# Row maxima of eight attention heads: folded once per head, then two heads at a time, with the key tiles filled by transfers

## The chip, the cores and the metric

The kernel runs on the 8 cores of one Trainium2 chip. Each core takes one of eight graphs (1024 nodes of width 128) and works alone; nothing is exchanged between cores. The metric is the device time in microseconds of the slowest core.

A core has five engines with their own instruction queues: TensorE (PE, matrix products into PSUM), VectorE (DVE), ScalarE (ACT), GpSimd (POOL) and SyncE (SP, which here only starts transfers). Each takes its instructions strictly in order, and waits on semaphores. PSUM is used as four units U0 to U3 of 128 x 1024 float32.

## What is computed

Four graph layers in a row, each after a layer norm and a ReLU, each added to x. Only the third one matters here: attention with eight heads of width 16, with the edge weight as a bias and missing edges masked.

```python
q = (h @ W_q.T).reshape(b, n, H, HD).transpose(0, 2, 1, 3)
k = (h @ W_k.T).reshape(b, n, H, HD).transpose(0, 2, 1, 3)
v = (h @ W_v.T).reshape(b, n, H, HD).transpose(0, 2, 1, 3)
edge_bias = jnp.einsum('bij,h->bhij', edge, W_e[:, 0])
scores = jnp.einsum('bhid,bhjd->bhij', q, k) / math.sqrt(HD) + edge_bias
scores = jnp.where(adj_mask[:, None], scores, -jnp.inf)
attn = jax.nn.softmax(scores, axis=-1)
out = jnp.einsum('bhij,bhjd->bhid', attn, v)
```

The softmax subtracts a value per row and head before the exponential. The kernel obtains it in a stage of its own, the maximum stage, from rough bfloat16 scores, ahead of the score stage that computes the exact scores and their exponentials.

## The kernel before, in words

The rows of a graph are cut into T = 8 tiles t of 128 rows; there are H = 8 heads h.

**Maximum stage (64 tiles, head by head).** For each head PE multiplies a q tile by `kh[h]`, a bfloat16 copy of k in which the 16 partitions of head h are kept and the others are zero (two products of 512 columns, L861). VectorE makes `kh[h]` by multiplying all of k by a 0/1 column (`head_keys`, L1225). `kh[h]` lies in the upper half of adjacency row tile h, so it can be written only once the mask of that tile is made and the exponential over that tile (`adj_sum`) is done. Row tiles 0 and 1 of a head are the *direct* ones: PE stops there, and VectorE adds the mask and takes the maximum in one instruction that reads PSUM (`direct_max`, L1249). For tiles 2 to 7 PE also adds the mask (two more products, L866); ScalarE copies each result to SBUF in bfloat16 (L500), into one of two buffers, `folds[:, h % 2]`, used by heads in turn. VectorE halves these six rows of 1024 in place: steps 0 and 1 (three tiles each, 1024 to 512), step 2 (512 to 256), 3 (to 128), 4 (to 64), all L1241, and a reduction over the last 64 columns (step 5, L1239). ScalarE may begin head h only when step 5 of head h - 2 is done.

**Order and units.** Each head's tiles come in the order 0, 2, 3, 4, 1, 5, 6, 7 (head 0: 0 to 7). From the fourth unit onward the PSUM units rotate, so that, for h of 1 and more, both direct tiles of a head, in places 0 and 4, use U0. PE can fill U0 again only when `direct_max` on it is done. All orders are written out by hand in the blocks of each engine; there is no scheduler. `wait_free`, `wait_full` and `wait_read` wait for a unit to be empty, filled and read.

**Around it.** k and q are split into three bfloat16 parts (`k_bits`, L1212, on VectorE; `q_bits`, L580, on ScalarE), with PE taking each part out of the unit in between (`take_out`, L825). SP writes the parts to DRAM (L384) and reads them back in another layout as `stacks` (L390), which the score stage needs. After heads 3 and 7 `shifts_of` turns the maxima into the row shifts (L1256 to L1259); PE transposes them, ScalarE copies them, SP sends them through DRAM into `stacks`. The first shift row is turned behind head 5.

**Score stage.** 64 tiles: PE forms the exact scores (L706), VectorE adds the bias (L1302), ScalarE takes the exponential (L611), PE multiplies by v (L877). GpSimd makes the bias tiles in `pm`, two buffers, using `m0` (L444 to L450), from the second row tile on only behind `mneg_ready`, the end of the maximum stage.

Of the kernel before, what the change touches and what calls it, by code (L numbers as in the profile page):

```python
# [14 lines left out]
P = 128  # L15
# [9 lines left out]
def graph_layers(nc, x_in, adj_rows, adj_cols, small_in, early_in, late_in, turned_in, out, scratch, shifts, rho_row, sizes):  # L25
# [59 lines left out]

    FOLDS = 6
    fold_order = []
    for h in range(H):
        fold_order += [(h - 1, 1), (h - 1, 2), (h, 0), (h - 1, 3), (h - 1, 4), (h - 1, 5)] if h else [(h, 0)]
    fold_order += [(H - 1, step) for step in range(1, FOLDS)]  # L90
# [34 lines left out]
    with ExitStack() as ctx:  # L125
# [53 lines left out]
        m0 = sb("m0", [P, N])  # L179
# [23 lines left out]
        xin = sb("xin", [P, T, P])  # L203
# [3 lines left out]
        tmpT = sb("tmpT", [P, N])  # L207
# [55 lines left out]
        k_head = sem("k_head")  # L263
        stacked = sem("stacked")
# [59 lines left out]
        def wait_fold(eng, h, step):  # L324
            eng.wait_ge(folded, fold_order.index((h, step)) + 1)
# [42 lines left out]
        def _(sp):  # L368
# [12 lines left out]

            for s in range(2):
# [29 lines left out]
        def _(pool):  # L412
# [54 lines left out]
            for g in range(2):  # L467
                norm(2, g)
            pool.wait_ge(mneg_ready, 2)
# [21 lines left out]
        def _(act):  # L491
# [99 lines left out]
            q_bits(1)  # L591


            for h in range(H):
                if h >= 2:
                    wait_fold(act, h - 2, FOLDS - 1)
                for n, t in enumerate(max_order(h)):
                    if (h, n) == (0, 3):
                        q_bits(2)
                    if t >= DIRECT:  # L600
                        to_sbuf(folds[:, h % 2, t - DIRECT, :], "max", h, t)
                if h == 5:
# [91 lines left out]
        def _(pe):  # L694
# [153 lines left out]
            for h in range(H):  # L848
                pe.wait_ge(k_head, h + 1)
                for n, t in enumerate(max_order(h)):  # L850
                    if (h, n) == (0, 1):
# [3 lines left out]
                    if (h, n) == (0, 3):  # L855
# [12 lines left out]
                if h == 5:  # L868
# [172 lines left out]
        def _(dve):  # L1041
# [210 lines left out]
            def shifts_of(c):  # L1252
                wait_fold(dve, 4 * c + 3, FOLDS - 1)
# [6 lines left out]

            for h in range(H):
                direct_max(h, 0)
                if h:
                    fold(h - 1, 1)
                    fold(h - 1, 2)
                else:
                    k_bits(1)
                direct_max(h, 1)
# [235 lines left out]
```

## Time and profile before

| | us |
|---|---|
| median of 3 runs | 313.13 (312.32 to 313.62) |
| profiled execution, its own time | 313.26 |
| its span, first to last instruction (slowest core, core 1) | 311.5 |
| spans of all cores | 307.7 to 311.5 |

| engine | busy us | share |
|---|---|---|
| PE | 283.8 | 91% |
| DVE | 258.6 | 83% |
| ACT | 224.4 | 72% |
| POOL | 125.1 | 40% |

Stages on core 1: the first product of the maximum stage starts at 66.60 us, the first score instruction on VectorE at 128.66 us, and the score stage runs to about 205 us. The granted TensorE clock is 1.00 in all of these stretches (2.4 GHz, the higher of its two levels). Shares over the whole span say little here, since each stage has another limit; a stage is read from the order of the instructions in it and from what each waited for. Durations of neighbours on an engine overlap a little, so the distance from one start to the next is what counts.

### The profile page before, as it was taken

How to read it: one execution, taken by the hardware profiler on the slowest of the kernel's cores; microseconds unless marked ns; L12 is line 12 of the kernel's file. 1: busy time of each engine (PE TensorE's matmuls, PEld its weight loads, DVE VectorE, ACT ScalarE, POOL GpSimd, SP SyncE). 2: the span in 40 equal slices, each digit the busy share in tenths (PEclk: the TensorE clock that was granted, in tenths of full speed). 3: DMA queues.
4: the chain of work that ended last, by engine and by line, in shares of the span. 5: the costliest groups of instructions: out<-in, count | busy, mean ns of one | idle time of the engine just before them, and what ended most of it. 6: DMA issues, size and time to landing. Idle time of an engine off the chain costs nothing.

```text
span 311.5 us, 4342 instructions; the slowest of 8 cores (307.7 to 311.5 us)
## 1 busy us (share of the span) xinstructions
PE 283.8 (91%) x1582; PEld 156.9 (50%) x1582; DVE 258.6 (83%) x431; ACT 224.4 (72%) x271; POOL 125.1 (40%) x68
## 2 busy tenths in 40 slices
PE   6899999889989899798989998988999999999992
PEld 6355647733434343631111111136643779999992
DVE  1725799887999999999999999977354979999985
ACT  1664748748878888488888888866669766979612
POOL 1591289500000000499998899992670000000000
PEclk9999999999999999999999999999999999999997
DMA  5999700005799000000000000000005300000001
GB/s 158 318 289 342 236 0 0 3 1 202 116 150 138 2 2 2 3 0 2 0 0 3 1 0 3 0 0 0 2 2 142 130 0 2 1 2 0 2 0 67
DMA packets 6872, 18.09 MB, mean 58 GB/s; under 512 B 802, under 2 KB 1346, under 8 KB 6850
## 3 DMA queue, kind: packets, MB, share of 16 engines
q1 hardware_dynamic: 6852, 17.83, 21.7%
q8 instruction: 12, 0.20, 0.3%
q14 instruction: 8, 0.07, 0.1%
HBM read 15.70 MB, written 2.13 MB: 57 GB/s over the span
## 4 chain that ended last, share of the span: by engine, by line
DVE 41%; PE 40%; issue 11%; ACT 3%; DMA 2%; POOL 1%; DVEq 0%; POOLq 0%
PE U L1012 18%; DVE ring L1302 11%; DVE ring L1241 7%; DVE U L1249 6%; PE U L729 5%; DVE adjN L1302 5%; DVE stat L1125 3%; PE U L960 3%; PE U L706 3%; PE U L1008 2%; ACT adjT L623 2%; DMA xin<-x_tiles 2%; POOL stat L425 1%; DVE st L1058 1%; PE U L861 1%
## 5 line engine op out<-in xcount | busy, mean ns | idle before, releaser
L1012 PEld LDWEIGHTS U<-stacks,ring 128*128 128x128 f32 x512 | 57.6, 192 | 1.4 <-issue 1.4
L1012 PE MATMUL U<-stacks,ring 128*128 128x129 f32 x512 | 57.7, 275 | 0.0
L444 POOL TENSOR_SCALAR m<-adjT 128x1024 f32<-128x1024 f32 x8 | 29.1, 3633 | 68.5 <-DVE mneg L1259 67.3
L1302 DVE SCALAR_TENSOR_TENSOR ring<-pm,col,U 128x1024 f32<-128x1024 f32 x44 | 53.0, 1272 | 0.0
L611 ACT ACTIVATE ring<-ring 128x1024 f32<-128x1024 f32 x44 | 46.5, 1057 | 6.5 <-DVE ring L1302 1.2
L500 ACT ACTIVATE ring<-U 128x1024 bf16<-128x1024 f32 x48 | 45.4, 1030 | 7.9 <-DVE mx L1239 5.6
L706 PE MATMUL U<-stacks 97*128 97x512 bf16 x128 | 38.7, 384 | 8.7 <-DVE ring L1302 5.5
L861 PE MATMUL U<-adjN,misc 128*128 128x512 bf16 x128 | 35.9, 379 | 3.8 <-DVE mx L1249 3.0
L729 PE MATMUL U<-adjT,hN 128*128 128x512 f32 x64 | 32.5, 644 | 2.7 <-ACT hN L495 2.7
L706 PEld LDWEIGHTS U<-stacks 97*128 97x128 bf16 x128 | 7.3, 97 | 48.3 <-DVE ring L1302 30.4
L1241 DVE TENSOR_TENSOR ring<-ring 128x1536 bf16<-128x1536 bf16 (+2 forms) x40 | 29.6, 755 | 2.0 <-ACT ring L500 1.4
L866 PE MATMUL U<-adjN,identB 128*128 128x512 bf16 x96 | 28.6, 379 | 0.0
L1302 DVE SCALAR_TENSOR_TENSOR adjN<-pm,col,U 128x1024 f32<-128x1024 f32 x20 | 24.3, 1273 | 0.0
L877 PE MATMUL U<-ring,va 128*32 128x512 f32 x176 | 23.2, 604 | 0.0
L611 ACT ACTIVATE adjN<-adjN 128x1024 f32<-128x1024 f32 x20 | 21.1, 1058 | 2.7 <-DVE adjN L1302 0.3
L861 PEld LDWEIGHTS U<-adjN,misc 128*128 128x128 bf16 x128 | 11.5, 97 | 21.7 <-DVE mx L1249 6.4
L449 POOL TENSOR_TENSOR pm<-m,adjT 128x1024 f32<-128x1024 f32 x8 | 19.0, 2374 | 3.7 <-DVEq L1292 3.4
L425 POOL TENSOR_TENSOR stat<-stat,col 128x2 f32<-128x2 f32 (+1 forms) x11 | 9.7, 880 | 26.1 <-DVE stat L1064 26.1
L1421 DVE SCALAR_TENSOR_TENSOR ring<-stacks,td,adjT 128x1024 f32<-128x1024 f32 x16 | 19.8, 1275 | 0.0
L729 PEld LDWEIGHTS U<-adjT,hN 128*128 128x128 f32 x64 | 12.3, 208 | 14.6 <-issue 13.9
L450 POOL TENSOR_TENSOR pm<-m,adjT 128x1024 f32<-128x1024 f32 x8 | 19.0, 2375 | 0.0
L752 PE MATMUL U<-ident 128*128 128x128 f32 x120 | 17.5, 303 | 1.6 <-POOL ident L418 1.6
(183 smaller groups left out, 458.9 us busy)
## 6 DMA issues: line engine op xcount, KB each, us to landing
adjT<-adj_cols SPq DMA_DIRECT2D x8, 512.0 KB, 11.0
adjN<-adj_rows SPq DMA_DIRECT2D x8, 512.0 KB, 18.7
stacks<-scratch_qk_parts SPq DMA_DIRECT2D x12, 256.0 KB, 11.9
scratch_qk_parts<-misc SPq DMA_DIRECT2D x2, 768.0 KB, 4.9
misc<-scratch_rho SPq DMA_DIRECT2D x3, 512.0 KB, 5.6
late_sb<-late SPq DMA_DIRECT2D x1, 900.0 KB, 21.1
xin<-x_tiles SPq DMA_DIRECT2D x2, 256.0 KB, 6.1
tmpT<-scratch_rho SPq DMA_DIRECT2D x1, 512.0 KB, 7.3
```

The costliest lines, as they stand in the source:

```text
L444: nc.gpsimd.tensor_scalar(m0[:, :], adjT[:, j, :], 0.0, MASKED, ALU.is_equal, ALU.mult).then_inc(m0_ready, 1)
L500: freed(nc.scalar.activation(dst, u[:, :], ACT.Copy), *key)
L611: nc.scalar.activation(score_tile(n), score_tile(n), ACT.Exp).then_inc(weights, 1)
L706: last = pe.matmul(half(u, i), lhsT, half(rhs, i), start=True, stop=True)
L729: last = pe.matmul(half(u, k), hN[:, m, :], half(adjT[:, m, :], k), start=(m == 0), stop=(m == T - 1 and k == 0), skip_group_check=True)
L861: last = pe.matmul(half(u, i), parts[:, 0, 0, t * P:(t + 1) * P], half(kh[h], i), start=True, stop=t < DIRECT)
L866: last = pe.matmul(half(u, i), identB[:, :], half(maskN[t], i), start=False, stop=True)
L877: last = pe.matmul(pv[32 * h4:32 * h4 + 32, k * HALF:(k + 1) * HALF], va[:, j, HG * g + h4, :], half(score_tile(b * HG + h4), k), start=(j ...
L1012: return pe.matmul(acc_of(h, t), ring[:, j, t * P:(t + 1) * P], vals[:, j, h, :], start=(j == 0 and t in (0, 3, 6)), stop=(j == T - 1), sk ...
L1241: ins = V.tensor_tensor(f[:, :, 0:width], f[:, :, 0:width], f[:, :, width:2 * width], ALU.max)
L1302: ins = V.scalar_tensor_tensor(score_tile(n), pm[:, bass.ds(sign[h] + (j % 2) * 2 * N, N)], wabs[:, h:h + 1], u[:, :], ALU.mult, ALU.add)
L1421: V.scalar_tensor_tensor(ring[:, j, :], rd[n % RD], td[:, j, h:h + 1], adjT[:, j, :], ALU.max, ALU.mult).then_inc(mixed, 1)
```

## The change

1. VectorE no longer makes the key tiles of heads 1 to 7. GpSimd clears `kh[h]` (`memset` of 128 x 512 float32, seven of them), then SP copies the 16 rows of head h out of `parts` by a transfer of 32 KB. PE waits for that transfer (`k_in`). `kh[0]` is made on VectorE in two halves, the second straight from PSUM. The transfers and the waits for the seven clears stand in SP's queue ahead of the parts' way to DRAM.
2. The first halving of a head (six tiles, 1024 to 512) is one instruction that writes to a buffer of its own, `halved` (over `m0`, `tmpT` and `xin`, now one tensor `three`); head 0's is still in two pieces. ScalarE's buffer is therefore free after this first halving.
3. Halvings to 256, 128 and 64 and the last reduction are done for two heads at once: the one to 256 in the even head behind the pair, before that head's second direct tile; the other three in the odd head behind it, after its second direct tile. They write `quartered`, in the second buffer of `pm`.
4. In head 0 tile 2 comes before tile 1, `mask(7)` comes later on VectorE, and `q_bits(1)`, `q_bits(2)` come after the first and third copied tile. `shifts_of(0)` comes one head later (behind head 5), and its transpose and copy behind head 6.

```diff
-        return [0, 2, 3, 4, 1, 5, 6, 7] if h else list(range(T))
+        return [0, 2, 3, 4, 1, 5, 6, 7] if h else [0, 2, 1, 3, 4, 5, 6, 7]
...
+        three = sb("three", [P, 3 * N])
+        m0, tmpT = three[:, 0:N], three[:, N:2 * N]
+        xin = three[:, 2 * N:3 * N].rearrange("p (t d) -> p t d", t=T)
+        halved = three[:, :].bitcast(BF16).rearrange("p (s k n) -> p s k n", s=2, k=T - DIRECT)
+        quartered = pm[:, 2 * N:2 * N + (T - DIRECT) * N // 4].bitcast(BF16).rearrange("p (s k n) -> p s k n", s=2, k=T - DIRECT)
...
+            sp.wait_ge(k_part, 1)
+            for h in range(1, H):
+                sp.wait_ge(k_zero, h)
+                sp.dma_start(kh[h][h * HD:(h + 1) * HD, :], parts[h * HD:(h + 1) * HD, 1, 0, :]).then_inc(k_in[h - 1], 16)
...
+            pool.wait_ge(k_part, 1)
+            for h in range(1, H):
+                wait_mask(pool, h)
+                pool.wait_ge(adj_sum, h + 1)
+                nc.gpsimd.memset(adjN[:, h, HALF:N], 0.0).then_inc(k_zero, 1)
...
-            q_bits(1)
 
             for h in range(H):
                 if h >= 2:
-                    wait_fold(act, h - 2, FOLDS - 1)
+                    wait_fold(act, "head", h - 2)
                 for n, t in enumerate(max_order(h)):
-                    if (h, n) == (0, 3):
-                        q_bits(2)
                     if t >= DIRECT:
                         to_sbuf(folds[:, h % 2, t - DIRECT, :], "max", h, t)
-                if h == 5:
+                    if h == 0 and n in (1, 3):
+                        q_bits(n // 2 + 1)
+                if h == 6:
...
-                pe.wait_ge(k_head, h + 1)
+                if h:
+                    pe.wait_ge(k_in[h - 1], 16)
+                else:
+                    pe.wait_ge(k_head, 2)
...
+            V.tensor_scalar(kh[0][:, 0:HALF], parts[:, 1, 0, 0:HALF], headm[:, 0:1], None, ALU.mult).then_inc(k_head, 1)
+            u = wait_full(dve, "k", 0)
+            V.tensor_scalar(kh[0][:, HALF:N], u[:, HALF:N], headm[:, 0:1], None, ALU.mult).then_inc(k_head, 1)
             k_bits(0)
 
-            def head_keys(*heads):
-                for h in heads:
-                    if h < POOL_MASKS:
-                        dve.wait_ge(pool_mask, h + 1)
-                    else:
-                        dve.wait_ge(mask_ready, h - POOL_MASKS + 1)
-                    dve.wait_ge(adj_sum, h + 1)
-                    V.tensor_scalar(kh[h], parts[:, 1, 0, :], headm[:, h:h + 1], None, ALU.mult).then_inc(k_head, 1)
-            head_keys(0)
-            mask(7)
-            def fold(h, step):
-                width = HALF >> max(step - 1, 0)
-                if step < 2:
-                    wait_read(dve, "max", h, DIRECT + 3 * step + 2)
-                    f = folds[:, h % 2, 3 * step:3 * step + 3, :]
+            def fold_head(h, a, b):
+                wait_read(dve, "max", h, b - 1)
+                k = slice(a - DIRECT, b - DIRECT)
+                f = folds[:, h % 2, k, :]
+                ins = V.tensor_tensor(halved[:, h % 2, k, :], f[:, :, 0:HALF], f[:, :, HALF:N], ALU.max)
+                if b == T:
+                    ins.then_inc(folded, 1)
+            def fold_pair(c, step):
+                if step == 2:
+                    wait_fold(dve, "head", 2 * c + 1)
+                    f = halved
                 else:
-                    wait_fold(dve, h, step - 1)
-                    f = folds[:, h % 2, 0:T - DIRECT, :]
-                if step == FOLDS - 1:
-                    ins = V.tensor_reduce(mx[:, h, DIRECT:T], f[:, :, 0:2 * width], AX.X, ALU.max)
+                    wait_fold(dve, step - 1, c)
+                    f = quartered
+                width = N >> step
+                if step == LAST_FOLD:
+                    ins = V.tensor_reduce(mx[:, 2 * c:2 * c + 2, DIRECT:T], f[:, :, :, 0:2 * width], AX.X, ALU.max)
                 else:
-                    ins = V.tensor_tensor(f[:, :, 0:width], f[:, :, 0:width], f[:, :, width:2 * width], ALU.max)
+                    ins = V.tensor_tensor(quartered[:, :, :, 0:width], f[:, :, :, 0:width], f[:, :, :, width:2 * width], ALU.max)
                 ins.then_inc(folded, 1)
...
+            dve.wait_ge(pm_ready, 1)
             for h in range(H):
                 direct_max(h, 0)
                 if h:
-                    fold(h - 1, 1)
-                    fold(h - 1, 2)
+                    fold_head(h - 1, DIRECT if h > 1 else 5, T)
                 else:
                     k_bits(1)
+                if h and h % 2 == 0:
+                    fold_pair(h // 2 - 1, 2)
                 direct_max(h, 1)
                 if h == 0:
                     k_bits(2)
-                    head_keys(1)
                     dve.wait_ge(adj_sum, T)
                     V.reciprocal(re, esum)
-                if h in (1, 2):
-                    head_keys(2 * h + 2, 2 * h + 3)
-                fold(h, 0)
-                if h == 0:
-                    head_keys(2, 3)
-                if h:
-                    fold(h - 1, 3)
-                    fold(h - 1, 4)
-                    fold(h - 1, 5)
-                if h == 4:
+                    mask(7)
+                    fold_head(0, DIRECT, 5)
+                if h % 2 and h > 1:
+                    for step in range(3, LAST_FOLD + 1):
+                        fold_pair(h // 2 - 1, step)
+                if h == 5:
                     shifts_of(0)
-            for step in range(1, FOLDS):
-                fold(H - 1, step)
+            fold_head(H - 1, DIRECT, T)
+            for step in range(2, LAST_FOLD + 1):
+                fold_pair(H // 2 - 1, step)
```

On VectorE, one head of the maximum stage before (head 3; `ISA` on L1249 is the direct maximum, the second one reads its accumulator):

```order
L1249 ISA U,mx<-U,mask 128x1024 [waits full0]
L1249 ISA mx 128x1
L1241 TENSOR_TENSOR ring<-ring 128x3x512 [waits free1]
L1241 TENSOR_TENSOR ring<-ring 128x6x256 [waits folded]
L1249 ISA U,mx<-U,adjN 128x1024 [waits full0]
L1249 ISA mx 128x1
...
L1241 TENSOR_TENSOR ring<-ring 128x3x512 [waits free1]
L1241 TENSOR_TENSOR ring<-ring 128x6x128 [waits folded]
L1241 TENSOR_TENSOR ring<-ring 128x6x64 [waits folded]
L1239 TENSOR_REDUCE mx<-ring 128x6 [waits folded]
```

Every direct maximum has halvings behind it. After, the same place on VectorE for heads 2 and 3 (a direct maximum is L1269 there):

```order
L1269 ISA U,mx<-U,mask 128x1024 [waits full0]
L1269 ISA mx 128x1
L1246 TENSOR_TENSOR three<-ring 128x3072 [waits free1]
L1261 TENSOR_TENSOR pm<-three 128x3072 [waits folded]
L1269 ISA U,mx<-U,adjN 128x1024 [waits full0]
L1269 ISA mx 128x1
L1269 ISA U,mx<-U,mask 128x1024 [waits full0]
L1269 ISA mx 128x1
L1246 TENSOR_TENSOR three<-ring 128x3072 [waits free1]
L1269 ISA U,mx<-U,adjN 128x1024 [waits full0]
L1269 ISA mx 128x1
L1261 TENSOR_TENSOR pm<-pm 128x12x128 [waits folded]
```

The second direct maximum of head 2 and the first one of head 3 now follow each other, both on U0 (`full0`). The end of the stage on VectorE after, from head 7's second direct maximum to the shifts:

```order
L1269 ISA U,mx<-U,adjN 128x1024 [waits full0]
L1269 ISA mx 128x1
L1261 TENSOR_TENSOR pm<-pm 128x12x128 [waits folded]
L1261 TENSOR_TENSOR pm<-pm 128x12x64 [waits folded]
L1259 TENSOR_REDUCE mx<-pm 128x2x6 [waits folded]
L1246 TENSOR_TENSOR three<-ring 128x3072 [waits free1]
L1261 TENSOR_TENSOR pm<-three 128x3072 [waits folded]
L1261 TENSOR_TENSOR pm<-pm 128x12x128 [waits folded]
L1261 TENSOR_TENSOR pm<-pm 128x12x64 [waits folded]
L1259 TENSOR_REDUCE mx<-pm 128x2x6 [waits folded]
L1276 TENSOR_TENSOR mneg<-col,stat 128x32 [waits free0,folded]
```

Two pairs (heads 4 and 5, heads 6 and 7) are finished behind the last direct maximum, where before there was the rest of two single heads.

## Rows read from the trace of the kernel before

**Rows 1.** Waits between 66 and 129 us: engine, waiter <- releaser: total us, times, longest.
```profile
ACT ring L500 <- DVE mx L1239: 5.6, 6, 1.6
PE U L861 <- DVE mx L1249: 3.0, 6, 1.0
```

**Rows 2.** Busy time by stretch: length, PE, PEld, DVE, ACT, POOL, clock, DMA, GB/s.
```profile
91.39:97.86 6.47, 5.49 (x26) 2.28 (x25) 6.37 (x12) 5.61 (x6) 0.00 (x0) 1.00 1.08 149
128.66:205.00 76.34, 68.06 (x389) 15.17 (x389) 76.34 (x64) 66.83 (x64) 71.22 (x27) 1.00 0.00 1
```

**Rows 3.** Timeline of VectorE: start, length, instruction (heads 2, 3 and 7).
```profile
84.14 1.22 DVE L1249 CUSTOM_DVE_ANT_0 U<-U,mask 128x1024 f32<-128x1024 f32 x1
...
91.39 1.22 DVE L1249 CUSTOM_DVE_ANT_0 U<-U,mask 128x1024 f32<-128x1024 f32 x1
...
94.39 1.23 DVE L1249 CUSTOM_DVE_ANT_0 U<-U,adjN 128x1024 f32<-128x1024 f32 x1
...
95.54 0.95 DVE L1241 TENSOR_TENSOR ring<-ring 128x1536 bf16<-128x1536 bf16 x1
...
96.41 0.95 DVE L1241 TENSOR_TENSOR ring<-ring 128x768 bf16<-128x768 bf16 x2
...
97.39 0.55 DVE L1239 TENSOR_REDUCE mx<-ring 128x6 f32<-128x384 bf16 x1
...
117.99 1.22 DVE L1249 CUSTOM_DVE_ANT_0 U<-U,mask 128x1024 f32<-128x1024 f32 x1
```

**Rows 4.** Groups by line and shape, 68 to 129 us: busy us, mean ns.
```profile
L500 ACT ACTIVATE ring<-U 128x1024 bf16<-128x1024 f32 x48 | 45.4, 1030 | 7.9 <-DVE mx L1239 5.6 <-PE U L866 2.0
...
L1241 DVE TENSOR_TENSOR ring<-ring 128x1536 bf16<-128x1536 bf16 x24 | 22.9, 955 | 1.7 <-ACT ring L500 1.4
...
L1239 DVE TENSOR_REDUCE mx<-ring 128x6 f32<-128x384 bf16 x8 | 4.4, 552 | 0.3
L1241 DVE TENSOR_TENSOR ring<-ring 128x768 bf16<-128x768 bf16 x8 | 4.4, 552 | 0.0
...
L1225 DVE TENSOR_SCALAR adjN<-misc,headm 128x1024 bf16<-128x1024 bf16 x7 | 3.1, 481 | 0.2 <-DVE misc L1212 0.2
L1241 DVE TENSOR_TENSOR ring<-ring 128x384 bf16<-128x384 bf16 x8 | 2.9, 358 | 0.3
L1212 DVE CAST misc<-U 128x1024 bf16<-128x1024 f32 x2 | 2.4, 1221 | 0.0
```

**Rows 5.** Timeline of PE: heads 0, 1 and 3, in brackets the idle time before.
```profile
66.60 0.59 PE L861 MATMUL U<-adjN,misc 128*128 128x512 bf16 x2 [0.67 <-issue]
...
76.07 0.59 PE L861 MATMUL U<-adjN,misc 128*128 128x512 bf16 x2
...
92.73 1.04 PE L861 MATMUL U<-adjN,misc 128*128 128x512 bf16 x4 [0.98 <-DVE mx L1249]
93.60 0.59 PE L866 MATMUL U<-adjN,identB 128*128 128x512 bf16 x2
```

**Rows 6.** Timeline of VectorE at the stage's start, in head 1 and at its end.
```profile
65.11 0.69 DVE L1212 CAST misc<-U 128x512 bf16<-128x512 f32 x1 [0.27 <-PE U L838]
66.02 0.48 DVE L1225 TENSOR_SCALAR adjN<-misc,headm 128x1024 bf16<-128x1024 bf16 x1 [0.22 <-DVE misc L1212]
...
76.86 1.23 DVE L1249 CUSTOM_DVE_ANT_0 U<-U,mask 128x1024 f32<-128x1024 f32 x1 [0.37 <-PE U L861]
...
127.42 0.55 DVE L1239 TENSOR_REDUCE mx<-ring 128x6 f32<-128x384 bf16 x1
...
128.66 1.28 DVE L1302 SCALAR_TENSOR_TENSOR ring<-pm,col,U 128x1024 f32<-128x1024 f32 x1
```

**Rows 7.** The largest clear on GpSimd, by line and shape.
```profile
L413 POOL MEMSET ident<- 128x128 f32 x1 | 0.2, 204 | 0.3 <-POOLq L1494 0.3
```

**Rows 8.** From the page: bytes moved in 40 slices, and a small transfer's landing.
```profile
GB/s 158 318 289 342 236 0 0 3 1 202 116 150 138 2 2 2 3 0 2 0 0 3 1 0 3 0 0 0 2 2 142 130 0 2 1 2 0 2 0 67
...
out_x<-adjN SPq DMA_DIRECT2D x1, 128.0 KB, 1.8
```

More of the change, by code:

```diff
@@ L81, in graph_layers @@
                 use(3, "q", 2)
-        if h == 5:
+        if h == 6:
             use(2, "maxT", 0)
     use(3, "maxT", 1)
-    FOLDS = 6
+    LAST_FOLD = 5
     fold_order = []
     for h in range(H):
-        fold_order += [(h - 1, 1), (h - 1, 2), (h, 0), (h - 1, 3), (h - 1, 4), (h - 1, 5)] if h else [(h, 0)]
-    fold_order += [(H - 1, step) for step in range(1, FOLDS)]
+        if h:
+            fold_order.append(("head", h - 1))
+        if h and h % 2 == 0:
+            fold_order.append((2, h // 2 - 1))
+        if h % 2 and h > 1:
+            fold_order += [(step, h // 2 - 1) for step in range(3, LAST_FOLD + 1)]
+    fold_order.append(("head", H - 1))
+    fold_order += [(step, H // 2 - 1) for step in range(2, LAST_FOLD + 1)]
     use(2, "v")
@@ L202, in graph_layers @@
         va = sb("va", [P, T, H, 32])
-        xin = sb("xin", [P, T, P])
         x = sb("x", [P, T, P])
@@ L206, in graph_layers @@
         hT = sb("hT", [P, N])
-        tmpT = sb("tmpT", [P, N])
         caT = sb("caT", [P, N])
@@ L263, in graph_layers @@
         k_head = sem("k_head")
+        k_zero = sem("k_zero")
+        k_in = [sem(f"k_in{h}") for h in range(1, H)]
         stacked = sem("stacked")
@@ L322, in wait_read, with wait_fold @@
             eng.wait_ge(free[u], n + 2)
-        def wait_fold(eng, h, step):
-            eng.wait_ge(folded, fold_order.index((h, step)) + 1)
+        def wait_fold(eng, step, i):
+            eng.wait_ge(folded, fold_order.index((step, i)) + 1)
         def apart(eng):
@@ L590, in _ @@
             act.sem_inc(free[uses[("q", 0)][0]], 1)
-            q_bits(1)
             for h in range(H):
                 if h >= 2:
-                    wait_fold(act, h - 2, FOLDS - 1)
+                    wait_fold(act, "head", h - 2)
                 for n, t in enumerate(max_order(h)):
-                    if (h, n) == (0, 3):
-                        q_bits(2)
                     if t >= DIRECT:
                         to_sbuf(folds[:, h % 2, t - DIRECT, :], "max", h, t)
-                if h == 5:
+                    if h == 0 and n in (1, 3):
+                        q_bits(n // 2 + 1)
+                if h == 6:
                     shift_row(0)
@@ L848, in _ @@
             for h in range(H):
-                pe.wait_ge(k_head, h + 1)
+                if h:
+                    pe.wait_ge(k_in[h - 1], 16)
+                else:
+                    pe.wait_ge(k_head, 2)
                 for n, t in enumerate(max_order(h)):
-                    if (h, n) == (0, 1):
+                    if (h, n) == (0, 2):
                         pe.wait_ge(taken_out, 2)
@@ L854, in _ @@
                         take_out(0, 1)
-                    if (h, n) == (0, 3):
+                    if (h, n) == (0, 4):
                         pe.wait_ge(q_part, 1)
@@ L867, in _ @@
                     filled(last, "max", h, t)
-                if h == 5:
+                if h == 6:
                     turn_shifts(0)
@@ L1252, in shifts_of @@
             def shifts_of(c):
-                wait_fold(dve, 4 * c + 3, FOLDS - 1)
+                wait_fold(dve, LAST_FOLD, 2 * c + 1)
                 wait_read(dve, "max", 4 * c + 3, DIRECT - 1)
@@ L1263, in _ @@
                 if h:
-                    fold(h - 1, 1)
-                    fold(h - 1, 2)
+                    fold_head(h - 1, DIRECT if h > 1 else 5, T)
                 else:
                     k_bits(1)
+                if h and h % 2 == 0:
+                    fold_pair(h // 2 - 1, 2)
                 direct_max(h, 1)
@@ L1270, in _ @@
                     k_bits(2)
-                    head_keys(1)
                     dve.wait_ge(adj_sum, T)
                     V.reciprocal(re, esum)
-                if h in (1, 2):
-                    head_keys(2 * h + 2, 2 * h + 3)
-                fold(h, 0)
-                if h == 0:
-                    head_keys(2, 3)
-                if h:
-                    fold(h - 1, 3)
-                    fold(h - 1, 4)
-                    fold(h - 1, 5)
-                if h == 4:
+                    mask(7)
+                    fold_head(0, DIRECT, 5)
+                if h % 2 and h > 1:
+                    for step in range(3, LAST_FOLD + 1):
+                        fold_pair(h // 2 - 1, step)
+                if h == 5:
                     shifts_of(0)
-            for step in range(1, FOLDS):
-                fold(H - 1, step)
+            fold_head(H - 1, DIRECT, T)
+            for step in range(2, LAST_FOLD + 1):
+                fold_pair(H // 2 - 1, step)
             shifts_of(1)
```

1 line of the change is left out of this document (removed).

## The prediction

> **What bounds the kernel now.** I read the granted clock, then the waits, then the maximum stage instruction by instruction, since nearly all of the change lies between its first product (66.60 us, [rows 5]) and the first score instruction on VectorE (128.66 us, [rows 6]). Behind that point the score stage is VectorE's alone: it is busy for 76.34 of 76.34 us [rows 2]. So whatever moves 128.66 moves the end of the kernel by as much, unless something of the score stage itself changes, and nothing of it does.
>
> In the maximum stage the reader is to see three engines that are nearly level. In head 3, from 91.39 to 97.86, VectorE is busy 6.37 of 6.47 us, PE 5.49, ScalarE 5.61 [rows 2]. PE's own pace is a little below VectorE's: two pairs of products (a pair fills a unit's two halves) take 93.60 - 92.73 = 0.87 us [rows 5], so one pair 0.435, and a head (14 pairs) 6.1 us. ScalarE waits for the last reduction of the head before the previous one (5.6 us in six waits), PE for a direct maximum (3.0 us in six) [rows 1]. Both are late because VectorE is.
>
> **VectorE's prices.** From start to start [rows 3]: a direct maximum 95.54 - 94.39 = 1.15; a halving of 1536 columns 96.41 - 95.54 = 0.87 where the next instruction doesn't wait for it. Where it does, the price is its whole duration and 0.035 more: 97.39 - 96.41 = 0.98 is 0.552 + 0.358 [rows 4] and twice 0.035. The durations 358, 552 and 955 ns for 384, 768 and 1536 columns [rows 4] are a line, 0.403 us for each 768, so 3072 columns take 0.955 + 0.806 = 1.76 (1.68 before an instruction that doesn't wait, 1.80 before one that does). The reduction stands in the trace in one size only, 0.552 for 384. For 768 the ends are 0.75 (only the halvings' 0.20 more) and 1.10 (twice); with the halvings' fixed part (0.358 - 0.20 = 0.157) it is 0.95, which I take.
>
> **What VectorE saves.** Seven key tiles at 0.481 less the overlap of some 0.08, 0.40 each [rows 4]: 2.8 us. Two heads cost 2 x 6.47 = 12.94 before. Now they cost four direct maxima 4.58, two first halvings 1.68 + 1.80, the one to 256 at 1.68, then 0.99 + 0.59 + 0.87 for the pair's rest: 12.19. That is 0.75 us less per pair, some 5 us in the whole stage with the keys.
>
> The Trainium skill, "VectorE: DVE Perf Modes", section "Rules for kernel authors", says that fusing doesn't help by itself and that the number of instructions is to be kept low. By it the change is a gain, which the next part takes back; what it would give is rival B.
>
> **What the new order costs.** Both direct tiles of a head use U0. Before, each direct maximum had 1.9 to 3 us of halvings behind it, in which PE refilled U0. Now D1 of an even head (its second direct maximum) is followed at once by D0 of the next head, on the same U0. Let D1 start at T. It ends at T + 1.23 [rows 3]; PE follows 0.12 later (91.39 + 1.22 = 92.61, PE at 92.73, [rows 3, 5]); from PE's start to a waiting direct maximum it is 76.86 - 76.07 = 0.79 [rows 5, 6]. So D0 starts at T + 2.14 and not T + 1.15: 1.0 us in which VectorE has nothing else in its order. Behind it stand the halving of the even head and D1 of the odd one. PE began the odd head at T + 1.35 and reaches its place 4 after 0.435 + 3 x 0.87 = 3.04, so D1 starts at T + 1.35 + 3.04 + 0.79 = T + 5.18, where VectorE would be ready at T + 2.14 + 1.15 + 1.68 = T + 4.97: another 0.2. Then 1.15 + 2.45 to the next D0 (T + 8.78), and 1.15 + 1.80 + 1.68 to the next even D1: T + 13.41. A pair of heads takes 13.4 us against 12.94, although it is less work.
>
> **The start of the stage.** The second half of `kh[0]` comes straight from PSUM: it starts where the cast did, at 65.11, takes 0.69 [rows 6], and PE follows 0.10 later (66.02 + 0.48 = 66.50, then 66.60, [rows 5, 6]), at 65.9 in place of 66.6. Casts of k at 1.22 [rows 4] and direct maxima alternate in head 0 as before, so the 0.7 stays: PE begins head 1 at 75.4 (before 76.07, [rows 5]) and D0(1) starts at 76.2. In head 1 VectorE has less work than PE (one halving of 1536 between its direct maxima), so PE sets the pace: head 2 on PE at 75.4 + 6.1 = 81.5, D0(2) at 82.3. Before it was 84.14 [rows 3]: a lead of 1.85 us, which is where the key tiles go.
>
> **The sum.** D1(2) at 82.3 + 1.15 + 1.80 + 1.68 = 86.9. D1(6) two pairs and the first shifts (0.75) later: 86.9 + 26.8 + 0.75 = 114.45. The shifts' price is the way from the last reduction to the first score, 128.66 - 127.42 = 1.24 [rows 6], less the reduction's 0.47. D0(7) at 114.45 + 2.14 = 116.6, before 117.99 [rows 3]: the lead is down to 1.4. D1(7) at 114.45 + 5.18 = 119.6. Now the end: 1.15, the rest of the third pair 0.99 + 0.59 + 0.87, so 123.2; by then ScalarE's last copy is done (PE at 118.8 + 0.435 + 2.6 = 121.8, plus 0.2 and 1.03, [rows 4]: 123.1). Head 7's first halving 1.80, then the fourth pair 1.80 + 0.99 + 0.59: the last reduction starts at 128.4. From there 1.24 + 0.40 for its double size: the first score at 130.0, against 128.66. The end from D0(7) takes 13.4 us where it took 10.7, as a pair's halvings wait for its second head. Net: 1.3 us later.
>
> The profiled execution took 313.26 us (span 311.5). With 1.3 it is 314.6; the median of the runs is 0.13 below the profiled one, so I predict 314.5 us. A measurement of this kernel can tell about 0.5% (1.57 us: 311.56 to 314.70) from no change, and this lies just inside.
>
> **What I cost at nothing.** *Key transfers.* k's first part is ready at about 66.4. A clear of 512 columns costs between 0.20 (the time of 128, [rows 7]) and four times that, 0.82; I take 0.5. With a transfer of under 1.8 us (that of 128 KB, [rows 8]) the key tile of head 1 is there by 69.5; PE asks at 75.4, 6 us later. The seventh clear waits for `mask(7)` at about 73; its tile is needed after 115. *The parts to DRAM* now stand in SP's queue behind that clear, by this walk 1 to 2 us later than behind the last casts alone. Their way back ended in slice 13 (about 101 us, [rows 8]) and is needed at 122, so 20 us cover it. *The first shift row* is turned at about 114.6 and sent by two small transfers, there by 120; even at 124 nothing would be late, as VectorE takes the first score at 130. *ScalarE's earlier release* (its 5.6 us of waits, [rows 1]) gives nothing further, as its 5.6 us of work a head are below PE's 6.1. *GpSimd's bias tiles* wait for the end of the stage before and after. The clears' effect on VectorE beyond this lies between nothing and 7 x 0.82 = 5.7 us; I take nothing, as in the nearest rows VectorE and GpSimd never work side by side in this stage (GpSimd 0.00, [rows 2]), while in the score stage they do, for 71.22 us, with VectorE never idle.
>
> **Rivals.** *B, faster: PE paces the stage.* If U0's round trip is not on the path, PE runs from 75.4 through seven heads of 6.1 to 117.8; last copy at 119.0; then 1.80 + 1.80 + 0.99 + 0.59 + 1.64 = 6.8: first score at 125.9, 2.8 us early, 310.3 us (313.26 - 2.8 - 0.13). It decides once VectorE waits under 0.3 us per even head. For it: VectorE has 5 us less to do. Against: PE's 0.98 us of idle at 92.73 [rows 5] is this very wait.
>
> *C, slower: the clears hold VectorE.* Three clears fall on 66.5 to 69, where direct maxima and casts of k alternate without a gap and PE waits for each. If VectorE stands for their time, 3 x 0.5 = 1.5 us come on top: 316.0; at 0.82, 317.0. The other four meet a VectorE that waits for PE and ScalarE anyway (about 5 us between 72 and 82 in my walk). For it: new work on an engine that was silent there. Against: the score stage's evidence above.
>
> The Trainium skill, "GPSIMD Engine Reference", section "Specifications", states that GpSimd's SBUF interfaces are shared with VectorE, with contention where a VectorE instruction has two SBUF inputs or runs in a two-port mode. By that rule the halvings and `mask(7)` would suffer and the direct maxima and casts, whose large input is PSUM, would not. No row before shows it for a clear.
>
> *D: the large instructions don't keep the halvings' rate.* If 3072 columns ran at half rate, each would cost 1.6 us more: eleven of them, some 18 us, 331 us. The access is as regular as before, so I give it 2 in 100.
>
> **Chances.** Forecast (313.5 to 315.6 as its own range, from the reduction's ends and 0.2 us of error per pair) 0.65; B 0.13; C 0.20; D 0.02. The forecast's range lies over the 314.70 mark: 0.41 of it below, 0.24 above. B gives faster 0.11 and 0.02 within. C and D give slower 0.20 and within 0.02. So faster 0.11, same 0.45, slower 0.44. The range that holds 8 in 10 goes from 312.2 (a third of the way to B) to 316.4 (C with middling clears).
>
> **What would show it.** Right: D0(3), D0(5), D0(7) each with an idle VectorE of about 0.9 us put down to PE's direct product; D0(2) near 82.3; pairs 13.4 apart; the first score 13.4 us behind D0(7). Wrong: no idle there and PE never waiting for U0 (B); direct maxima or halvings longer than 1.23 and 1.76 beside clears, or PE waiting for a key transfer (C); halvings of 3.3 us (D). If the start brings a lead other than 1.85 at D0(2), the forecast moves by the difference.

## The result

The changed kernel takes 316.75 us (median of 4 runs, 315.56 to 318.04); the kernel before, in the same set of runs, 312.73 us. The ratio is 1.013, 95% interval 1.0103 to 1.0157: slower by 4.0 us. I had forecast 314.5 us, 1.3 us slower, with a range up to 316.4. Ratios compare executions in the faster of two states only; in the slower one the cores of a die show a lower granted clock, whichever kernel runs.

The execution can be cut at three starts on VectorE that both kernels have: the first cast of k (L1205 before, L1225 after), the first score instruction (L1302, L1320), and the first copy of the attention's sum behind the last score. All times below are distances between these starts, read from the timeline of each core. I call them the maximum stage, the score stage, and the rest; the rest runs to the end of the span.

| us | maximum stage | score stage | rest |
|---|---|---|---|
| before, 8 cores | 66.03 to 66.04 | 76.61 to 76.63 | 106.1 to 106.3 |
| after, 8 cores | 67.57 to 67.59 | 78.12 to 78.26 (5 cores), 79.08 to 79.10 (3 cores) | 106.1 to 106.5 |

So the maximum stage lost 1.54 us on every core and the score stage, whose instructions the change leaves as they were, 1.5 or 2.5 us. Together 3.1 to 4.0 us; the slowest core counts, and in the profiled execution it is one of the three with the larger loss. The span of core 1 grew only from 311.5 to 313.8 us because its first cast of k came at 60.93 and not 62.63 us; that start differs by up to 3.7 us between the cores of one execution (58.95 to 62.63 before), ahead of everything that the change touches.

The profile page after, clock and DMA lines (40 slices of the span):

```profile
PEclk9799999999999999689999999999999999999999
DMA  6999500005997000000000000000005400000001
```

The 6 and the 8 in slices 17 and 18 (about 126 to 141 us) stand just where the score stage begins (the 7 in slice 2 lies in the loading). Busy time by stretch says what PE did before it (length, PE, PEld, DVE, ACT, POOL, clock, DMA share, GB/s; core 1, after):

```profile
124.00:126.00 2.00, 2.00 (x19) 1.92 (x18) 1.97 (x2) 1.02 (x1) 0.00 (x0) 1.00 0.00 0
126.00:128.00 2.00, 0.11 (x1) 0.00 (x0) 1.90 (x4) 0.00 (x0) 0.00 (x0) 1.00 0.00 0
128.00:130.00 2.00, 0.54 (x2) 0.23 (x3) 1.91 (x5) 0.46 (x2) 1.30 (x1) 0.56 0.00 0
...
132.00:134.00 2.00, 2.00 (x9) 1.64 (x8) 1.15 (x2) 1.12 (x2) 1.92 (x2) 0.50 0.00 0
...
136.00:138.00 2.00, 2.00 (x18) 0.99 (x16) 2.00 (x3) 1.21 (x2) 1.81 (x2) 1.00 0.00 0
```

PE is idle for 1.89 of the 2 us ahead of 128; then its clock is 0.56, 0.50 (1.2 GHz, the lower of its two levels), and 1.00 again by 136. Meanwhile VectorE, never idle in this stage before [rows 2], is busy only 1.15 of 2 us. The timeline of PE there, before (core 1):

```profile
126.00 2.17 PE L752 MATMUL U<-ident 128*128 128x128 f32 x18
128.74 0.27 PE L844 MATMUL U<-ident,mneg 128*32 128x128 f32 x1 [0.57 <-issue]
130.00 0.61 PE L706 MATMUL U<-stacks 97*128 97x512 bf16 x2 [0.99 <-DVE ring L1302]
130.44 0.83 PE L752 MATMUL U<-ident 128*128 128x128 f32 x6
```

and after:

```profile
123.94 2.17 PE L769 MATMUL U<-ident 128*128 128x128 f32 x18
128.57 0.37 PE L861 MATMUL U<-ident,mneg 128*32 128x128 f32 x1 [2.47 <-issue]
129.84 1.03 PE L723 MATMUL U<-stacks 97*128 97x512 bf16 x2 [0.89 <-DVE ring L1320]
130.66 1.49 PE L769 MATMUL U<-ident 128*128 128x128 f32 x6
```

The rows with `ident` alone are filling products: PE multiplies the identity by itself, and nothing reads the result (`keep_clock` in the kernel, with their numbers in `WARM`). A pair of score products takes 1.03 us where at full clock it takes 0.61, and the six filling instructions behind it 1.49 where they took 0.83. The nine filling products (18 instructions, L769) end at 126.1, and the transposition of the shifts waits 2.47 us for VectorE. Before, they ended at 128.2 and that wait was 0.57 us, as the maximum stage's end was 2.7 us shorter. In both kernels PE stands for another 0.9 to 1.0 us behind the transposition. On the three cores with the larger loss (1, 5 and 7) the transposition itself already took 0.37 us in place of 0.27, so the clock had fallen within the 2.47 us; on cores 2, 4 and 6 even the first score products still took 0.60, and the clock fell behind them.

The maximum stage itself went as walked through. VectorE after, core 1:

```profile
80.63 1.23 DVE L1269 CUSTOM_DVE_ANT_0 U<-U,mask 128x1024 f32<-128x1024 f32 x1 [1.73 <-PE U L881]
81.78 1.75 DVE L1246 TENSOR_TENSOR three<-ring 128x3072 bf16<-128x3072 bf16 x1
83.57 1.76 DVE L1261 TENSOR_TENSOR pm<-three 128x3072 bf16<-128x3072 bf16 x1
85.25 1.22 DVE L1269 CUSTOM_DVE_ANT_0 U<-U,adjN 128x1024 f32<-128x1024 f32 x1
87.45 1.23 DVE L1269 CUSTOM_DVE_ANT_0 U<-U,mask 128x1024 f32<-128x1024 f32 x1 [0.93 <-PE U L881]
...
98.68 1.22 DVE L1269 CUSTOM_DVE_ANT_0 U<-U,adjN 128x1024 f32<-128x1024 f32 x1
100.89 1.23 DVE L1269 CUSTOM_DVE_ANT_0 U<-U,mask 128x1024 f32<-128x1024 f32 x1 [0.93 <-PE U L881]
...
115.06 1.23 DVE L1269 CUSTOM_DVE_ANT_0 U<-U,mask 128x1024 f32<-128x1024 f32 x1 [0.93 <-PE U L881]
...
118.09 1.23 DVE L1269 CUSTOM_DVE_ANT_0 U<-U,adjN 128x1024 f32<-128x1024 f32 x1
...
126.85 0.95 DVE L1259 TENSOR_REDUCE mx<-pm 128x12 f32<-128x768 bf16 x1
```

The three idle stretches of 0.93 us stand ahead of the first direct maxima of heads 3, 5 and 7; the second direct maxima of heads 2 and 4 are 98.68 - 85.25 = 13.43 us apart, where 12.94 was the price before [rows 2] and 13.41 the forecast. The reduction of 768 columns takes 0.95 us, the large halvings 1.75 and 1.76. ScalarE no longer waits for VectorE's last reduction (5.6 us, [rows 1]), but for PE:

```profile
ACT ring L519 <- PE U L886: 8.4, 11, 1.8
DVE U L1269 <- PE U L881: 7.0, 7, 1.7
```

### The profile page after: what moved, and what is told of

It reads as the page before. It is cut to its first block, busy times and chain, and to the rows that moved or that the text cites. A ratio compares the mean times of both kernels' runs of the same rounds, so it can differ in the third digit from the quotient of the medians.

```text
span 313.8 us, 4328 instructions; the slowest of 8 cores (311.0 to 313.8 us)
## 1 busy us (share of the span) xinstructions
PE 283.6 (90%) x1582; PEld 158.4 (50%) x1582; DVE 255.1 (81%) x402; ACT 224.6 (72%) x271; POOL 128.4 (41%) x75
## 4 chain that ended last, share of the span: by engine, by line
PE 42%; DVE 41%; issue 10%; ACT 3%; POOL 1%; DMA 1%; DVEq 0%; POOLq 0%
PE U L1032 18%; DVE ring L1320 11%; DVE U L1269 5%; DVE adjN L1320 5%; PE U L746 5%; DVE three L1246 4%; PE U L723 3%; DVE stat L1145 3%; PE U L980 3%; PE U L881 2%; DVE pm L1261 2%; PE U L1028 2%; ACT adjT L640 2%; DMA three<-x_tiles 1%; PE U L769 1%
## 5 line engine op out<-in xcount | busy, mean ns | idle before, releaser
L1320 DVE SCALAR_TENSOR_TENSOR ring<-pm,col,U 128x1024 f32<-128x1024 f32 x44 | 53.4, 1273 | 2.1 <-PE U L723 1.8
L458 POOL TENSOR_SCALAR three<-adjT 128x1024 f32<-128x1024 f32 x8 | 29.1, 3633 | 58.1 <-DVE mneg L1279 56.9
L519 ACT ACTIVATE ring<-U 128x1024 bf16<-128x1024 f32 x48 | 45.8, 1024 | 9.0 <-PE U L886 8.4
L723 PE MATMUL U<-stacks 97*128 97x512 bf16 x128 | 40.1, 396 | 8.9 <-DVE ring L1320 5.6
L746 PE MATMUL U<-adjT,hN 128*128 128x512 f32 x64 | 31.4, 625 | 2.7 <-ACT hN L514 2.6
L1320 DVE SCALAR_TENSOR_TENSOR adjN<-pm,col,U 128x1024 f32<-128x1024 f32 x20 | 24.3, 1272 | 0.0
L463 POOL TENSOR_TENSOR pm<-three,adjT 128x1024 f32<-128x1024 f32 x8 | 19.0, 2375 | 6.2 <-DVEq L1310 6.0
L769 PE MATMUL U<-ident 128*128 128x128 f32 x120 | 18.3, 312 | 1.6 <-POOL ident L432 1.6
L769 PEld LDWEIGHTS U<-ident 128*128 128x128 f32 x120 | 17.9, 229 | 2.9 <-POOL ident L432 1.6
L464 POOL TENSOR_TENSOR pm<-three,adjT 128x1024 f32<-128x1024 f32 x8 | 19.0, 2373 | 0.0
L496 POOL TENSOR_TENSOR adjT<-adjT,caT 128x1024 f32<-128x1024 f32 x8 | 18.7, 2402 | 0.1
```

The lines of the kernel that those rows point to most:

```text
L458: nc.gpsimd.tensor_scalar(m0[:, :], adjT[:, j, :], 0.0, MASKED, ALU.is_equal, ALU.mult).then_inc(m0_ready, 1)
L519: freed(nc.scalar.activation(dst, u[:, :], ACT.Copy), *key)
L723: last = pe.matmul(half(u, i), lhsT, half(rhs, i), start=True, stop=True)
L746: last = pe.matmul(half(u, k), hN[:, m, :], half(adjT[:, m, :], k), start=(m == 0), stop=(m == T - 1 and k == 0), skip_group_check=True)
L769: pe.matmul(U[3][:, 0:P], ident[:, :], ident[:, :], start=True, stop=True)
L1320: ins = V.scalar_tensor_tensor(score_tile(n), pm[:, bass.ds(sign[h] + (j % 2) * 2 * N, N)], wabs[:, h:h + 1], u[:, :], ALU.mult, ALU.add)
```

## The experiments

**The clock at the start of the score stage.** Two kernels change nothing but the number of filling products at the end of the maximum stage (`WARM[5]`): more of them in the changed kernel, none in the kernel before.

```diff
-    WARM = (11, 2, 14, 8, 4, 9, 3)
+    WARM = (11, 2, 14, 8, 4, 19, 3)
```

> The changed kernel, with 19 filling products of PE instead of 9 in the tail of the maximum stage, so that PE no longer stands idle for 2.5 us ahead of the first scores. Theory (the clock): the changed kernel's score stage is 1.6 to 2.5 us longer than before only because TensorE falls to half its clock at the stage's start. Then the maximum stage stays at 67.6 us (from the first cast of k to the first score instruction on VectorE), the score stage goes back from 78.1-79.1 to 76.6 us on every core, no stretch at half clock is left there, and the time is 314.3 to 314.7 us (ratio to the kernel before about 1.005). Rival (the buffers or GpSimd): the score stage is longer because of where the buffers lie or of what GpSimd does, and stays at 78 us or more with the clock at 1.00; then the time stays near 316.5 us.

Measured: ratio to the kernel before 1.0071 (1.0043 to 1.0098; about 1.005 expected). Maximum stage 67.58 to 67.60, score stage 76.94 to 76.95 us on all eight cores. PE and the clock at the same place (core 7, whose stage lies 2 us later):

```profile
125.93 4.41 PE L769 MATMUL U<-ident 128*128 128x128 f32 x38
130.57 0.27 PE L861 MATMUL U<-ident,mneg 128*32 128x128 f32 x1 [0.23 <-issue]
```

```profile
130.00:132.00 2.00, 0.77 (x6) 0.35 (x5) 1.91 (x5) 0.46 (x2) 1.31 (x1) 1.00 0.01 1
132.00:134.00 2.00, 2.00 (x15) 1.67 (x14) 2.00 (x2) 1.87 (x2) 2.00 (x1) 1.00 0.03 7
```

Ten more products of no use take 1.2 to 2.1 us out of the score stage: the clock stays at 1.00 and VectorE is busy for all of 132 to 134. The buffers' new places and GpSimd's work are as in the changed kernel, so that rival is out for this part of the loss. The stage is still 0.33 us longer than before, and the trace shows where:

```profile
146.44 8.43 DVE L1320 SCALAR_TENSOR_TENSOR ring<-pm,col,U 128x1024 f32<-128x1024 f32 x7 [0.29 <-issue]
```

VectorE stands for 0.3 us ahead of its 14th score instruction, on all eight cores of this kernel and of the changed one, and the profile names no releaser. The kernel before doesn't have it, nor do the versions below with the moved halving, which have the same buffers, so the buffers are not its cause; what is stays open.

The kernel before, with 0 in place of 9:

> The kernel before, with no filling products (0 instead of 9) in the tail of the maximum stage: PE stands idle for about 2.7 us there, as in the changed kernel, and nothing else is changed. Theory (the clock): TensorE falls to half its clock at the start of the score stage, which then takes 78.1 to 79.1 us instead of 76.62; the maximum stage stays at 66.03 us; the time rises by 1.6 to 2.5 us, to about 315 us. Rival (the idle stretch in PE is harmless): score stage 76.6 us, time unchanged at 313 us.

Measured: ratio 1.0052 (1.0032 to 1.0072), median 314.70 us (about 315 expected). Maximum stage 66.03 to 66.04, score stage 77.80 to 77.91 us on six cores and 79.15 and 79.17 on two. Core 3:

```profile
127.81 0.27 PE L844 MATMUL U<-ident,mneg 128*32 128x128 f32 x1 [2.73 <-DVE mneg L1259]
128.91 1.03 PE L706 MATMUL U<-stacks 97*128 97x512 bf16 x2 [0.84 <-DVE ring L1302]
129.74 1.49 PE L752 MATMUL U<-ident 128*128 128x128 f32 x6
```

```profile
128.00:130.00 2.00, 1.16 (x5) 0.73 (x5) 2.00 (x2) 1.32 (x2) 2.00 (x1) 0.53 0.02 4
130.00:132.00 2.00, 2.00 (x9) 1.57 (x9) 1.33 (x2) 1.66 (x2) 1.92 (x2) 0.50 0.01 4
```

An idle stretch of 2.73 us gives the old kernel the changed kernel's two groups of cores, 1.2 to 1.3 and 2.5 us above 76.62. So this loss has nothing to do with the change but the length of that stretch. The Trainium skill, "TensorE: Matmul & The Clock Gate", part 1, says that the throttled rate is the array's default state and that activity releases it; the four traces agree (0.50 behind 2.47 and 2.73 us of idle, 1.00 again under the score products; 1.00 throughout behind 0.23 and 0.57).

**The round trip through U0.** In the changed kernel the halving of a pair to 256 columns goes behind the second direct maximum; the wait keeps the next first halving from writing over its input.

```diff
                 direct_max(h, 0)
                 if h:
+                    if h % 2 and h > 1:
+                        wait_fold(dve, 2, h // 2 - 1)
                     fold_head(h - 1, DIRECT if h > 1 else 5, T)
...
-                if h and h % 2 == 0:
-                    fold_pair(h // 2 - 1, 2)
                 direct_max(h, 1)
+                if h and h % 2 == 0:
+                    fold_pair(h // 2 - 1, 2)
```

> The changed kernel, with one move: in each even head the halving of a pair from 512 to 256 columns stands behind the second direct maximum instead of ahead of it, so that VectorE has work while PE refills U0. Theory (the round trip): the three idle stretches of 0.93 us ahead of the first direct maxima of heads 3, 5 and 7 go, direct maxima start earlier, and by the rows' prices the maximum stage takes 64.2 us instead of 67.57 (before: 66.03). The half clock at the start of the score stage stays (score stage 78 to 79 us), so the time is 312.7 to 313.5 us, about that of the kernel before. Rival (VectorE's total work or PE's pace decides anyway): the idle stretches move to another place and the maximum stage stays above 67 us, the time above 316 us.

Measured: ratio 1.0018 (0.9987 to 1.005), median 314.15 us (312.7 to 313.5 expected). Maximum stage 64.49 to 64.53 us, score stage 77.93 to 79.27. VectorE, core 4:

```profile
85.39 1.23 DVE L1269 CUSTOM_DVE_ANT_0 U<-U,adjN 128x1024 f32<-128x1024 f32 x1
86.54 1.75 DVE L1261 TENSOR_TENSOR pm<-three 128x3072 bf16<-128x3072 bf16 x1
88.41 1.23 DVE L1269 CUSTOM_DVE_ANT_0 U<-U,mask 128x1024 f32<-128x1024 f32 x1
...
113.76 1.23 DVE L1269 CUSTOM_DVE_ANT_0 U<-U,mask 128x1024 f32<-128x1024 f32 x1 [0.19 <-PE U L881]
...
127.19 1.28 DVE L1322 SCALAR_TENSOR_TENSOR ring<-pm,col,U 128x1024 f32<-128x1024 f32 x1
```

The large halving lies where VectorE stood idle, and the next direct maximum has no wait. One instruction in another place is worth 3.07 us in this stage; the walk by prices said 3.4. The last two rows, head 7's first direct maximum and the first score instruction, are used further down.

Both edits together:

> Both of the foregoing edits in the changed kernel: the halving to 256 behind the second direct maximum, and 19 filling products in the tail instead of 9. If the two causes are apart and add up, the maximum stage takes 64.2 us and the score stage 76.6 us, and the time is 313.0 - 1.8 = 311.2 us, ratio to the kernel before 0.994, faster than both kernels. If the two causes are one (the clock falls because the stage is late), this is no faster than the better one of the two single edits.

Measured: ratio 0.9946 (0.9925 to 0.9967; 0.994 expected), maximum stage 64.50 to 64.52, score stage 76.70 to 76.72 us. The two causes are apart and add up, and this version is faster than both kernels. Where its score stage begins (127.32 us on core 1) the clock stays at 1.00:

```profile
126.00:128.00 2.00, 1.42 (x12) 1.05 (x10) 1.87 (x5) 0.27 (x1) 0.48 (x1) 1.00 0.00 0
128.00:130.00 2.00, 1.35 (x9) 1.06 (x10) 2.00 (x3) 1.24 (x2) 2.00 (x1) 1.00 0.02 4
```

**The two halves of the change.** First the key transfers alone, in the kernel before (an excerpt: SP's transfers and PE's waits for them are those of the change):

```diff
+            pool.wait_ge(k_part, 1)
+            for h in range(1, H):
+                wait_mask(pool, h)
+                pool.wait_ge(adj_sum, h + 1)
+                nc.gpsimd.memset(adjN[:, h, HALF:N], 0.0).then_inc(k_zero, 1)
...
-                    head_keys(1)
...
-                if h in (1, 2):
-                    head_keys(2 * h + 2, 2 * h + 3)
...
-                if h == 0:
-                    head_keys(2, 3)
```

> The kernel before, with the key tiles of heads 1 to 7 made by GpSimd's clears and SP's transfers, and nothing else of the change. Theory (order and work as walked through by the rows): VectorE loses seven instructions of 0.40 us. Those of head 0 lie in stretches where it waits for ScalarE or PE, so only the four behind heads 1 and 2 come off the path: the maximum stage takes 64.4 us instead of 66.03, the score stage 76.6 as before, the time is 1.6 us less, 311.5 us (ratio 0.995). Rival (the clears hold VectorE, or a transfer is late): the stage stays at 66 us or more, or PE shows a wait for a transfer.

Measured: ratio 0.9971 (0.9949 to 0.9994; 0.995 expected), maximum stage 64.59 to 64.62 us (1.43 less than before), score stage 76.80 to 76.94. No transfer is waited for; in the changed kernel each took

```profile
adjN<-misc SPq DMA_DIRECT2D x7, 32.0 KB, 1.9
```

The seven clears take 4.14 us in all (in the changed kernel the first six take 2.85), and do touch VectorE (GpSimd's and VectorE's timeline, core 3):

```profile
64.87 4.14 POOL L479 MEMSET adjN<- 128x512 f32 x7 [4.31 <-DVE misc L1226]
```

```profile
65.03 0.65 DVE L1239 TENSOR_SCALAR adjN<-misc,headm 128x1024 bf16<-128x1024 bf16 x1 [0.22 <-DVE misc L1226]
65.59 1.08 DVE L1204 TENSOR_SCALAR adjN<-adjN 128x1024 bf16<-128x1024 f32 x1
66.60 1.23 DVE L1263 CUSTOM_DVE_ANT_0 U<-U,mask 128x1024 f32<-128x1024 f32 x1
67.75 1.22 DVE L1226 CAST misc<-U 128x1024 bf16<-128x1024 f32 x1
```

Beside the clears the first key tile takes 0.65 us where it took 0.48 [rows 6], and the mask of tile 7 takes 1.08, against 0.69 for the same instruction without a clear beside it (63.16 us on this core). The direct maximum and the cast, whose large input lies in PSUM, keep their 1.23 and 1.22. GpSimd is slowed as well: its third clear, beside that mask, takes 1.07 us where the others without such a neighbour take 0.52. The Trainium skill, "GPSIMD Engine Reference", section "Specifications", says that the two engines share SBUF interfaces, with contention where a VectorE instruction has two SBUF inputs or runs in a two-port mode. The trace fits it as far as it goes: the instructions with their large input in PSUM are untouched, the two slowed ones have theirs in SBUF, and no row tells their mode. The 0.17 us on the first key tile are most of the distance between the 64.4 expected and the 64.6 measured (the first direct maximum comes 0.16 us later behind the first cast than before). In the changed kernel the mask of tile 7 comes later and has no clear beside it.

Then the pairwise halvings without the transfers: the changed kernel, with `head_keys` back on VectorE.

```diff
+                    head_keys(1)
                     dve.wait_ge(adj_sum, T)
                     V.reciprocal(re, esum)
                     mask(7)
                     fold_head(0, DIRECT, 5)
+                    head_keys(2, 3)
+                if h in (1, 2):
+                    head_keys(2 * h + 2, 2 * h + 3)
```

> The changed kernel, with the key tiles of heads 1 to 7 made by VectorE again as before, the halvings and all else as changed. Theory (the round trip takes back what the keys give): head 1 and the even heads leave VectorE idle for 1.7 and 0.9 us just where the key tiles 4 to 7 stand, and head 0 for 2.5 us where 1 to 3 stand, so 2.8 us of extra work add under 0.5 us: the maximum stage takes 67.6 to 68.0 us, the score stage 78 to 79 us, the time 316.3 to 316.8 us. Rival (the transfers' gain is in the changed kernel and the pairs cost 4 us more): the stage takes 69 us or more, the time 318 us or more.

Measured: ratio 1.0121 (1.0077 to 1.0166), median 316.46 us (316.3 to 316.8 expected), maximum stage 67.57 to 67.59 us, the same as with the transfers, and score stage 77.93 to 79.25.

```profile
87.09 1.22 DVE L1265 CUSTOM_DVE_ANT_0 U<-U,adjN 128x1024 f32<-128x1024 f32 x1
...
88.24 0.88 DVE L1236 TENSOR_SCALAR adjN<-misc,headm 128x1024 bf16<-128x1024 bf16 x2
89.30 1.23 DVE L1265 CUSTOM_DVE_ANT_0 U<-U,mask 128x1024 f32<-128x1024 f32 x1 [0.19 <-PE U L869]
```

Two key tiles fit into the round trip of head 2 (0.93 us of idle became 0.88 of work, 0.19 of idle). In the kernel before the transfers are worth 1.43 us, in the changed kernel nothing.

Last, the converse: the transfers and the new start, with the halvings of before.

```diff
-                    fold_head(h - 1, DIRECT if h > 1 else 5, T)
+                    fold(h - 1, 1)
+                    fold(h - 1, 2)
...
+                fold(h, 0)
+                if h:
+                    fold(h - 1, 3)
+                    fold(h - 1, 4)
+                    fold(h - 1, 5)
+                if h == 4:
+                    shifts_of(0)
```

> The changed kernel with the halvings of before (in place, head by head, and the first shifts in head 4 with their transpose behind head 5): it keeps the key transfers, the first key tile straight from PSUM and the new order in head 0. By the rows: the start is 0.65 us earlier, the four key tiles behind heads 1 and 2 are gone (1.6 us), a head costs 6.47 us as before, the end takes 10.7 us as before. Maximum stage 63.8 us, score stage 76.6 us since PE's idle stretch at the end is as short as before, time 313.1 - 2.2 = 310.9 us (ratio 0.993), faster than both kernels. If instead the pairwise halvings carry a gain of their own, this is slower than the version with the halving behind the direct maximum and the warm end (311.9 us, maximum stage 64.50 us).

Measured: 310.59 us, ratio 0.9925 (0.9901 to 0.9949). Maximum stage 63.81 to 63.83 us (expected 63.8), score stage 76.80 to 76.88. By the medians of the stages and the point ratios it is the fastest version here, though its interval overlaps that of the one with the moved halving. Head 7's two direct maxima, the last reduction and the first score instruction (core 5, whose first cast of k is at 62.71):

```profile
115.85 1.22 DVE L1255 CUSTOM_DVE_ANT_0 U<-U,mask 128x1024 f32<-128x1024 f32 x1
...
118.86 1.23 DVE L1255 CUSTOM_DVE_ANT_0 U<-U,adjN 128x1024 f32<-128x1024 f32 x1
...
125.28 0.55 DVE L1245 TENSOR_REDUCE mx<-ring 128x6 f32<-128x384 bf16 x1
...
126.52 1.28 DVE L1304 SCALAR_TENSOR_TENSOR ring<-pm,col,U 128x1024 f32<-128x1024 f32 x1
```

6.4 us lie between the last direct maximum and the last reduction, where the changed kernel has 126.85 - 118.09 = 8.8. With these rows the stage can be cut in two at head 7's first direct maximum, in three kernels that all have the key transfers and the new start:

| us | first cast of k to head 7's first direct maximum | from there to the first score instruction |
|---|---|---|
| halvings head by head | 53.14 | 10.67 |
| by pairs, one halving moved (core 4, first cast at 62.66) | 51.10 | 13.43 |
| by pairs, the changed kernel (core 1, first cast at 60.93) | 54.13 | 13.44 |

So the pairs do carry a gain of their own: with VectorE's idle stretches filled they reach head 7 some 2.0 us earlier. The end takes back 2.8 us, and the stage is 0.7 us longer (64.50 against 63.82).

## Why the prediction was wrong

**The step that failed** is the last sentence of the first paragraph: "unless something of the score stage itself changes, and nothing of it does". Its instructions did not change, but the speed of PE in its first microseconds did. The sum had the term for the longer end (13.4 us in place of 10.7) and used it for VectorE alone. The same 2.7 us are idle time of PE, since the nine filling products are a fixed number. Read from the trace of before, the filling products end at 128.2 and the first scores follow at 130.0, at a clock of 1.00 throughout; I never asked what the clock does if that stretch grows. None of the rivals had it either. The score stage was put at no change and took 1.5 us more on five cores and 2.5 on three. Of this the clock is 1.2 to 1.3 and 2.1 us, which the ten added filling products give back; the rest is the idle 0.3 us ahead of the 14th score instruction, whose cause stays open.

**Right, with sizes.** From the first cast of k: the first direct maximum of head 2 was walked to 19.7 us and came at 19.70; that of head 7 to 54.0, and came at 54.13; the first score to 67.4, and came at 67.57. The round trip (0.93 idle per even head), the pair's 13.4 us, the end of 13.4 us from head 7's first direct maximum (128.50 - 115.06) and the 0.95 us of the reduction were as stated. The stage's loss was sized at 1.34 (130.0 against 128.66) and is 1.54.

**Costed at nothing, and nothing it was:** the key transfers, the parts' way to DRAM, the first shift row, the bias tiles; no engine waits for a transfer in this stage of the changed kernel. ScalarE's earlier release gave nothing, as said.

**Rivals.** B (PE paces the stage) did not come about in the changed kernel. Its condition was the right one, for with the round trip gone the stage fell by 3.07 us, but its price was not: 1.53 us better than before, where B had 2.8 (and 75.4 + 7 x 6.1 is 118.1, not 117.8). C (the clears hold VectorE) was wrong for the changed kernel, where the direct maxima and casts beside the clears keep 1.23 and 1.22 us, though six clears fell there and not three. The mechanism exists for other instructions: 0.17 and 0.39 us. D did not occur. My evidence against C was read from a stage whose VectorE instruction takes a PSUM input, and could not have shown that.

**The account of the change,** by the stage lengths: transfers and start alone 63.82, so 2.21 us better than before; the pairwise halvings on top 67.58, 3.76 us worse. Of these, 3.07 us go with the one halving ahead of the direct maximum. What is left, 0.7 us (64.50 against 63.82), is the end, where two pairs are finished: it costs 2.8 us more, and the pairs' smaller work ahead of it gives 2.0 back.

## What to carry to other kernels

When a stage gets longer or its end is moved, ask what each engine does meanwhile, TensorE's idle stretch ahead of the next dense part above all: a fixed number of filling products is tuned to one length and must be counted again with every change ahead of it. Less work on the engine that sets the pace is worth what the order lets it be: where two consumers of one buffer follow each other in its queue, the refill of that buffer is idle time, and one instruction of the same length between them gives it back. Work in larger batches saves a fixed price per instruction (2.0 us here), but it piles up at the stage's end (2.8 us here), where nothing lies beside it.

## What the runs showed of the hardware

With an idle stretch of PE of 2.5 to 2.7 us ahead of the transposition the granted clock fell to 0.50, in it or within the first score products, in all sixteen core traces of the changed kernel and of the old one without filling products; with 0.2 or 0.6 us it stayed at 1.00. The price was 1.2 to 1.3 us on most cores and 2.1 to 2.5 on the others, seen as VectorE waiting for score products (0.85 and 0.92 us at 133.14 and 135.34 in the changed kernel). GpSimd's clear of 512 columns costs 0.47 us from start to start where VectorE reads PSUM beside it (six in 2.85 us). Beside two of VectorE's instructions that work in SBUF both engines were slower (VectorE 0.65 for 0.48 and 1.08 for 0.69 us, a clear 1.07 for 0.52), and beside those with their large input in PSUM neither was. A pass of a PSUM unit from one direct maximum through PE to the next left VectorE idle for 0.93 us each time.
